# Value tiles 0 and 1 first in QKV, the projection evicted by ScalarE and its residual added by GpSimd, both images' values transposed by VectorE

**Profiler page.** The page is one execution under the profiler, slowest core; times in us unless marked ns, Lnnn a source line. Parts: engine busy times, 40 slices in busy tenths (PEclk is TensorE's granted clock), DMA queues, the critical chain, the costliest instruction groups (busy, mean ns, idle before and its releaser), DMA issues.

```text
span 4787.4 us, 110617 instructions
## 1 busy us (share of the span) xinstructions
PE 4670.7 (98%) x34818; PEld 4648.6 (97%) x34818; DVE 4298.0 (90%) x11025; ACT 3198.6 (67%) x7877; POOL 988.8 (21%) x1093
## 2 busy tenths in 40 slices
PE   7999999999999999999999999999999999999999
PEld 7999999999999999999999999999999999999999
DVE  8989989889899898998988989989899898898997
ACT  6667676666666666667666666666666766666665
POOL 3212122122121221212212212122121221221211
PEclk9999999999999999999999999999999999999999
DMA  2211112111111121111211111111111121111111
GB/s 72 57 43 53 46 46 59 40 53 51 48 53 38 53 56 43 53 45 46 58 41 53 51 48 53 38 53 56 43 53 44 48 57 42 53 51 48 53 38 49
DMA packets 133100, 238.15 MB, mean 50 GB/s; under 512 B 9858, under 2 KB 69394, under 8 KB 133076
## 3 DMA queue, kind: packets, MB, share of 16 engines
q1 hardware_dynamic: 133076, 237.85, 17.4%
HBM read 140.56 MB, written 97.26 MB: 50 GB/s over the span
## 4 chain that ended last, share of the span: by engine, by line
PE 72%; issue 10%; DVE 10%; ACT 7%; DVEq 1%; DMA 0%; SPq 0%
PE psA L287 23%; PE psA L434 14%; PE psL L287 10%; PE psM L287 8%; PE psM L412 8%; PE psL L412 6%; ACT q_hi L477 6%; DVE q_lo L695 4%; DVE psC L665 3%; PE psL L403 1%; PE psM L403 1%; DVE shared L665 1%; DVE shared L671 1%; ACT vpad L523 1%; PE psA L305 0%
## 5 line engine op out<-in xcount | busy, mean ns | idle before, releaser
L665 DVE SCALAR_TENSOR_TENSOR psC<-vpad,par,psC 128x406 f32<-128x406 f32 x3072 | 1780.9, 630 | 0.0
L540 ACT ACTIVATE probs<-probs,nmax 112x196 f32<-112x196 f32 x1792 | 796.6, 447 | 788.3 <-DVE nmax L732 788.3
L287 PE MATMUL psA<-x_hi,w_lo 128*128 128x392 f32 x2304 | 795.5, 345 | 8.6 <-DVE x_lo L646 8.6
L287 PE MATMUL psA<-x_lo,w_hi 128*128 128x392 f32 x2304 | 788.7, 342 | 0.0
L287 PE MATMUL psA<-x_hi,w_hi 128*128 128x392 f32 x2304 | 787.9, 342 | 0.0
L434 PE MATMUL psA<-qa,shared 105*128 105x196 f32 x4096 | 694.1, 330 | 4.2 <-DVE shared L776 4.2
L434 PEld LDWEIGHTS psA<-qa,shared 105*128 105x128 f32 x4096 | 680.4, 191 | 4.5 <-DVE shared L776 4.5
L695 DVE SCALAR_TENSOR_TENSOR q_lo<-qk,th,q_hi 128x392 fp32r<-128x392 f32 x1024 | 578.6, 617 | 35.1 <-ACT q_hi L477 28.1
L477 ACT ACTIVATE q_hi<-qk,th 128x392 fp32r<-128x392 f32 x1024 | 582.1, 620 | 6.0
L469 ACT ACTIVATE o_hi<-shared 128x392 fp32r<-128x392 f32 x512 | 271.6, 531 | 459.3 <-DVE shared L776 459.3
L287 PE MATMUL psL<-k_hi,q_lo 128*112 128x196 f32 x2048 | 535.4, 261 | 7.1 <-DVE q_lo L695 4.7
(11 more groups left out here) (86 smaller groups left out, 10297.5 us busy)
## 6 DMA issues: line engine op xcount, KB each, us to landing
by_key<-probs SPq DMA_DIRECT2D x256, 224.0 KB, 3.7
qa<-by_key SPq DMA_DIRECT2D x128, 448.0 KB, 4.1
xs<-in_x SPq DMA_DIRECT2D x64, 588.0 KB, 3.8
shared<-in_x SPq DMA_DIRECT2D x64, 588.0 KB, 3.8
out<-shared SPq DMA_DIRECT2D x63, 588.0 KB, 3.1
qa<-in_wqkv SPq DMA_DIRECT2D x3, 768.0 KB, 6.8
stage_wp<-in_wp SPq DMA_DIRECT2D x1, 1536.0 KB, 10.3
probs<-in_ones SPq DMA_DIRECT2D x64, 7.0 KB
```

The source lines that it names most:

```text
L287: last = nc.tensor.matmul(dst, w, r, start=(begin and n == 0), stop=(end and n == 2))
L540: nc.scalar.activation(row, row, ACT.Exp, bias=nmax[:, img, b:b + 1], scale=-1.0, accum_out=rowsum[:, img, b:b + 1]).then_inc(s_exp, 1)
L665: nc.vector.scalar_tensor_tensor(a if tap == 7 else sums, src, taps[:, c, TAPS[tap]:TAPS[tap] + 1], a if tap == 0 else sums, MUL, ADD).the ...
```

**Timings so far.**

| what | value |
|---|---|
| median of three runs | 4788.93 us (4788.69 to 4789.64) |
| the profiled execution | 4789.19 us, span 4787.4 us |
| granted TensorE clock | 0.998 of full speed |
| TensorE busy | 4670.7 us, 98% |
| VectorE busy | 4298.0 us, 90% |
| ScalarE busy | 3198.6 us, 67% |
| GpSimd busy | 988.8 us, 21% |
| DMA | 50 GB/s over the span |

**Task.**

```python
# x: (128, 384, 14, 14) f32; 8 heads, key size 32, value size 128 per head
def ref(x, ...):                                  # called with the group-normalised x
    q = conv1x1_bn(x, qw, qb, q_s, q_t).reshape(B, NH, KD, N).transpose(0, 1, 3, 2)
    k = conv1x1_bn(x, kw, kb, k_s, k_t).reshape(B, NH, KD, N).transpose(0, 1, 3, 2)
    v4 = conv1x1_bn(x, vw, vb, v_s, v_t)          # 1024 channels
    vl = depthwise_conv3x3(v4, lvw)
    vl = (vl + lvb) * lv_s + lv_t
    v = v4.reshape(B, NH, D, N).transpose(0, 1, 3, 2)
    attn = einsum('bhid,bhjd->bhij', q, k) * SCALE + ab[:, BIAS_IDXS]
    attn = softmax(einsum('bhij,gh->bgij', attn, th1w) + th1b)
    attn = einsum('bhij,gh->bgij', attn, th2w) + th2b
    o = einsum('bhij,bhjd->bhid', attn, v)        # back to (B, 1024, 14, 14)
    return conv1x1_bn(relu(o + vl), pw, pb, p_s, p_t)
out = x + ref(group_norm(x, 32))
```

**Patch.** The matmuls of value tiles 0 and 1 come ahead of q and k, and ScalarE's order of evictions, high parts and centre taps is laid out anew. ScalarE evicts the three projection tiles to a new tile `proj` with scale and shift, and GpSimd adds that to the residual in `res`, where it added the shift before; VectorE's three evictions are gone, and TensorE and the group sums wait for ScalarE's. VectorE's two transposes take both images; the stores, the loads back and the copies to head-major order are doubled, and TensorE's 16 transposes with ScalarE's four copies of them are gone. The order of low parts and convolution taps on VectorE changes.

```diff
 PART = VT * BLK
-TURNED = BLOCKS * PART
...
-        x_lo = sb("x_lo", [P, 2, CT, PIX], f32r)
+        x_lo = over("x_lo", [P, 2, CT, PIX])
+        proj = sb("proj", [P, CT, COLS])
...
         turned = probs[:, :, :, :].rearrange("p i b n -> p (i b n)")[:, TURNED_AT:].rearrange(
-            "p (b c n) -> p b c n", b=BLOCKS, c=VT)
-        by_key = nc.dram_tensor("by_key", (BLOCKS * BLK, DH), f32, kind="Internal").ap()
-        raw = qa[:, 2 * RES * HP:2 * RES * HP + 2 * DH].rearrange("p (j n) -> p j n", j=2)
+            "p (i b c n) -> p i b c n", i=2, b=BLOCKS, c=VT)
+        by_key = nc.dram_tensor("by_key", (2, BLOCKS * BLK, DH), f32, kind="Internal").ap()
+        raw = [qa[:, 2 * RES * HP:2 * RES * HP + 2 * DH].rearrange("p (j n) -> p j n", j=2),
+               qk[:, :, :, :].rearrange("p a k n -> p (a k n)")[:, 0:2 * DH].rearrange("p (j n) -> p j n", j=2)]
...
-                for a in range(QUADS):
-                    sp.dma_start(by_key.rearrange("(b r) (a n) -> r a b n", r=BLK, a=QUADS)[:, a, :, :],
-                                 turned[a * BLK:(a + 1) * BLK, :, :, :].rearrange("p b c n -> p b (c n)")
-                                 ).then_inc(s_vt_out, 16)
+                for img in range(2):
+                    for a in range(QUADS):
+                        sp.dma_start(by_key[img].rearrange("(b r) (a n) -> r a b n", r=BLK, a=QUADS)[:, a, :, :],
+                                     turned[a * BLK:(a + 1) * BLK, img, :, :, :].rearrange("p b c n -> p b (c n)")
+                                     ).then_inc(s_vt_out, 16)
...
-                for jc in range(2):
-                    sp.dma_start(raw[0:ROWS, jc, :], by_key[jc * HALF:jc * HALF + ROWS, :]).then_inc(s_raw, 16)
+                for img in range(2):
+                    for jc in range(2):
+                        sp.dma_start(raw[img][0:ROWS, jc, :],
+                                     by_key[img, jc * HALF:jc * HALF + ROWS, :]).then_inc(s_raw[img], 16)
...
-                    pe.wait_ge(s_out, 3 * (t - 1) + 2)
+                    pe.wait_ge(s_pout, 3 * (t - 1) + 1)
...
-                for m in range(4):
-                    if m >= 2:
-                        pe.wait_ge(s_qk_sb, 4 * t + m - 1)
-                    elif not first:
+                for m in range(2):
+                    if not first:
                         pe.wait_ge(s_add, 8 * t - 1 + m)
-                    qkv_tile(m, m).then_inc(s_qk_mm, 1)
+                    qkv_tile(m, 4 + m).then_inc(s_v_mm, 1)
                     if first and m == 0:
                         bias_table()
-                for m in range(VT):
-                    if m >= 2:
+                for m in range(4):
+                    if m < 2:
+                        pe.wait_ge(s_v_sb, VT * t + m + 1)
+                    else:
+                        pe.wait_ge(s_qk_sb, 4 * t + m - 1)
+                    qkv_tile(m, m).then_inc(s_qk_mm, 1)
+                for m in range(2, VT):
+                    if m >= 4:
                         pe.wait_ge(s_v_sb, VT * t + m - 1)
                     else:
-                        pe.wait_ge(s_qk_sb, 4 * t + 3 + m)
+                        pe.wait_ge(s_qk_sb, 4 * t + m + 1)
                     qkv_tile(m, 4 + m).then_inc(s_v_mm, 1)
...
-                            pe.wait_ge(s_out, 3 * (t - 1) + 3)
+                            pe.wait_ge(s_pout, 3 * (t - 1) + 2)
...
-                def bank_free(use):
-
+                for use, (img, n) in enumerate(USES):
                     if use < 4:
                         pe.wait_ge(s_score, 28 * t + 22 + 2 * use)
-                        return
-                    i, what, n = USES[use - 4]
-                    if what == "vt":
-                        pe.wait_ge(s_vt_sb, 6 * t + 2 + n + 1)
                     else:
-                        pe.wait_ge(s_mix_sb, 14 * t + 7 * i + n + 1)
-
-                for use, (img, what, n) in enumerate(USES):
-                    bank_free(use)
-                    if what == "vt":
-                        jc, cg = divmod(n, 2)
-                        for c in range(4):
-                            at_ = PITCH + 1 + img * PITCH * PITCH + jc * HALF
-                            mm = nc.tensor.transpose(mix_bank(use)[:, c * P:(c + 1) * P],
-                                                     vpad[:, 4 * cg + c, at_:at_ + HALF], ident[:, :])
-                        mm.then_inc(s_vt_mm, 1)
-                    else:
-                        pe.wait_ge(s_exp, 28 * t + 14 * img + 2 * n + 2)
-                        pe.wait_ge(s_mixw, 8 * t + 4 * img + group(2 * n + 1) + 1)
-                        bank = mix_bank(use)[:, 0:4 * HP].rearrange("p (j g b i) -> p j g b i", j=2, g=NH, b=2)
-                        for jc in range(2):
-                            for b in range(2):
-                                mm = nc.tensor.matmul(bank[:, jc, :, b, :],
-                                                      probs[0:HP + 1, img, 2 * n + b, jc * HALF:(jc + 1) * HALF],
-                                                      mixw[0:HP + 1, img, 2 * n + b, :].rearrange("p (g i) -> p g i", g=NH),
-                                                      start=True, stop=True)
-                        mm.then_inc(s_mix_mm, 1)
+                        pe.wait_ge(s_mix_sb, 14 * t + use - 3)
+                    pe.wait_ge(s_exp, 28 * t + 14 * img + 2 * n + 2)
+                    pe.wait_ge(s_mixw, 8 * t + 4 * img + group(2 * n + 1) + 1)
+                    bank = mix_bank(use)[:, 0:4 * HP].rearrange("p (j g b i) -> p j g b i", j=2, g=NH, b=2)
+                    for jc in range(2):
+                        for b in range(2):
+                            mm = nc.tensor.matmul(bank[:, jc, :, b, :],
+                                                  probs[0:HP + 1, img, 2 * n + b, jc * HALF:(jc + 1) * HALF],
+                                                  mixw[0:HP + 1, img, 2 * n + b, :].rearrange("p (g i) -> p g i", g=NH),
+                                                  start=True, stop=True)
+                    mm.then_inc(s_mix_mm, 1)
                 if first:
                     pe.wait_ge(s_wplo, 1)
                 else:
-                    pe.wait_ge(s_out, 3 * t + 1)
+                    pe.wait_ge(s_pout, 3 * t)
                 if not last:
                     pe.wait_ge(s_ab, t + 2)
 
                 for img in range(2):
-                    pe.wait_ge(s_vt_sb, 6 * t + 4 * img + 2)
+                    pe.wait_ge(s_vt_sb, 4 * t + 2 * img + 2)
                     pe.wait_ge(s_mix_sb, 14 * t + 7 * img + 7)
...
-            def head_major(t, jc):
-                act.wait_ge(s_raw, 32 * (t + 1))
-                nc.scalar.copy(vt[0:HALF, 0, jc, :].rearrange("p (c a n) -> p c a n", c=VT, a=QUADS),
-                               raw[0:HALF, jc, :].rearrange("p (a c n) -> p c a n", a=QUADS, c=VT)
+            def head_major(t, img, jc):
+                act.wait_ge(s_raw[img], 32 * (t + 1))
+                nc.scalar.copy(vt[0:HALF, img, jc, :].rearrange("p (c a n) -> p c a n", c=VT, a=QUADS),
+                               raw[img][0:HALF, jc, :].rearrange("p (a c n) -> p c a n", a=QUADS, c=VT)
                                ).then_inc(s_vt_sb, 1)
 
+            def projected(t, m):
+
+                act.wait_ge(s_proj_mm, 3 * (t - 1) + m + 1)
+                nc.scalar.activation(proj[:, m, :], psA[:, m % 2, 0:COLS], ACT.Identity, bias=p_t[:, m:m + 1],
+                                     scale=p_s[:, m:m + 1]).then_inc(s_pout, 1)
+
             def step(t, first, last):
...
-                between_qk = {m: [(mixed_high, 0, 2 * m), (mixed_high, 0, 2 * m + 1)] for m in range(4)}
-                between_v = {0: [(key_high, 0)], 1: [(key_high, 1), (conv_centre, 0)], 2: [(conv_centre, 1)],
-                             3: [(mixed_high, 1, 0), (mixed_high, 1, 1)], 4: [(mixed_high, 1, 2), (mixed_high, 1, 3)],
-                             5: [(mixed_high, 1, 4), (mixed_high, 1, 5)], 6: [(mixed_high, 1, 6), (mixed_high, 1, 7)],
-                             7: [(conv_centre, 2), (conv_centre, 3)]}
-                for m in range(4):
...
+                if first:
+                    act.wait_ge(s_zero, 1)
+                else:
+                    act.wait_ge(s_turned, 2 * t)
+                    act.wait_ge(s_conv, 64 * t)
+                values(0)
+                if not first:
+                    act.wait_ge(s_olo, 8 * t)
+                conv_centre(t, 0)
+                values(1)
+                conv_centre(t, 1)
+                if first:
+                    act.wait_ge(s_wlo, CT)
+                else:
+                    act.wait_ge(s_qlo, 16 * t)
+                    act.wait_ge(s_av_mm, 8 * t)
+                query_or_key(0)
+                mixed_high(t, 0, 0)
+                mixed_high(t, 0, 1)
+                query_or_key(1)
+                mixed_high(t, 0, 2)
+                if not first:
+                    act.wait_ge(s_logit_mm, 14 * t)
```

(145 more changed lines are left out.)

5 lines of the change are left out of this document (1 added, 4 removed).

**Effect.** Faster: a run takes 2.8% less time than it did.

The kernel with the change takes 4652.2 us (4652.12 to 4653.7), the kernel before 4789.0 us: a ratio of 0.9715 (95% interval 0.9698 to 0.9732), 137 us faster. The forecast was 4606 us with a range of 4582 to 4665 us; the gain is 137 us where 183 us were forecast.

The account below looks back on a forecast made before the run. TensorE, busy 98% of the span, was taken to set the time: 4789 - 113 (transposes) - 80 (group-sum wait) = 4596 us, plus about 10 us for VectorE stalls, gave 4606 us, range 4582 to 4665 us.

Parts of the forecast that it names:

- 16 transposes a pair: TensorE's transposes of the second image's values go: four blocks of 0.44 us, 1.76 us a pair, 113 us over 64 pairs.
- the wait of the small group-sum matmul: TensorE waits 1.3 us for VectorE's eviction of the second projection tile; moved to ScalarE, the 80.5 us should go.
- stalls behind a late VectorE: About 10 us added for small stalls of VectorE around the low parts of q and the last convolutions.
- just balanced: VectorE's 67.6 us busy plus 3.4 us idle behind attention-value matmuls make 71 us, against about 71 us a pair.
- GpSimd's add: GpSimd gets three adds near 1.03 us each instead of three cheaper ones, and is busy 21%.
- VectorE's busy time: VectorE loses three evictions of 0.615 us while its two transposes double: net +0.4 us, to about 67.6 us a pair.
- the doubled transposes: VectorE's two transposes, taking both images' values, double from 1.11 us.
- the way to a slower kernel: Late doubled transposes and stores hold up logits or scores, over 3 us a pair, about 4830 us; chance of slower 0.06.
- ScalarE kept up: ScalarE, busy 67%, adds two 1.06 us copies and three evictions against four copies; its mixing stretch should fit 10.7 us.

**Why the prediction was right, and which term was too small.**

**Main cause of the gain.** TensorE was busy nearly all the time, and the change takes two things off its path. One is its 16 transposes a pair of the second image's values, 1.76 us a pair by the trace of before, 113 us over 64 pairs. The other is the wait of the small group-sum matmul for the eviction of the second projection tile, 80.5 us. With VectorE still doing the evictions, but early, and both images' values transposed by VectorE, the kernel took 4594.7 us, against 4789 - 113 - 80 = 4596 us. That kernel has the new order of QKV and of ScalarE's work too, and no run separates the transposes from the order; but TensorE had no other regular wait that an order could end. With the projection part alone (ScalarE evicts, GpSimd adds the residual) on the kernel before, it took 4716.0 us: 73 us less, 7 us short of the 80.5. The two terms were read rightly, and so was the direction; the measured 4652.2 us lies inside the forecast of 4582 to 4665 us.

**The term that was too small.** The prediction allowed 10 us for stalls behind a late VectorE; the whole change is 57.5 us slower than the same kernel with the projection part undone. In its trace TensorE stands once a pair at the third block of attention-value matmuls, waiting for VectorE's first sum: 0.66 us by its matmuls, 0.96 us by its weight loads. Over 62 pairs the weight loads wait 59 us more than at the one wait at the start, which is the 57.5 us.

**What that wait is made of.** The time follows one stretch, VectorE's way from its last score to its first attention-value sum:

| kernel | taps and evictions behind the last score | the two first taps | last score to first sum | weight loads wait, a pair | time |
|---|---|---|---|---|---|
| projection part undone (VectorE evicts, early) | 28 and 1 | 1.18 us | 15.96 us | none | 4594.7 us |
| the residual adds cut to one column | 30 | 1.20 us | 16.52 us | 0.46 us | 4621.8 us |
| two taps moved ahead of the scores | 28 | 2.32 us | 16.56 us | 0.49 us | 4622.1 us |
| the change | 30 | 1.69 us | 17.03 us | 0.96 us | 4652.2 us |
| adds 0 and 1 moved into the scores | 30 | 1.68 us | 17.02 us | 0.95 us | 4652.3 us |
| third add moved ahead | 30 | 1.69 us | 17.03 us | 0.96 us | 4654.3 us |

Half a microsecond there is 30 us in the run. Two parts make the change's 17.03 us: it leaves 30 taps behind the last score, where the kernel before had 28 and an eviction, and GpSimd's third add runs beside the two first taps and stretches them by 0.5 us.

**The step of the argument that failed.** The prediction compared busy time and idle time of VectorE over a whole pair (67.6 + 3.4 = 71 us, "just balanced"). That sum does not say where the slack lies. On the stretch that decides, VectorE had this much in the kernel before, at its first sum:

```profile
2465.48 0.57 DVE L776 TENSOR_TENSOR shared<-psA,shared 128x392 f32<-128x392 f32 x1 [0.88 <-PE psA L434]
```

TensorE's 1.76 us of transposes lay within the same stretch, so taking them out used up the slack before VectorE was given any more work: with the projection part undone the first sum comes just in time. Most of the other idle time counted in the 3.4 us is spent between the later sums (0.29 us each), at TensorE's pace. Ahead of the scores, on the other hand, VectorE has time to spare. It waits 0.69 us a pair for logits in the score stretch of the changed kernel; with adds 0 and 1 moved away from the low parts of q, those took 2.72 us in place of 3.50, VectorE waited 0.53 us more for logits, and the kernel took 4652.3 us, no less. Time saved ahead of that wait cannot be carried over it, and what lies behind it decides. So moving two taps ahead of the scores, with no work saved, was worth 30 us.

**GpSimd's add was priced for GpSimd only.** 1.03 us was expected and 1.04 us measured, and GpSimd has room. What it does to VectorE was left out. VectorE's busy time was to rise by 0.4 us a pair and rose by 1.7 us (4298.0 to 4405.2 us over 64), although the doubled transposes added no more than the evictions took away (118.2 against 118.1 us busy). With the residual adds cut to one column it was 4339.7 us: the adds are 65.5 of the 107 us. The low part of q fell from 677 to 629 ns and the first tap from 718 to 659 ns. The doubled stores of the values are not the reason: they are still there with the projection part undone, where the two first taps took 1.18 us. The trace of before held the sign of it already: a `k_lo` operation on GpSimd ran beside one first tap, which took 0.86 us where the mean is 670 ns.

```profile
2411.49 1.03 POOL L834 TENSOR_TENSOR k_lo<-qk,k_hi 128x392 fp32r<-128x392 f32 x1 [0.38 <-ACT k_hi L481]
...
2412.11 0.86 DVE L665 SCALAR_TENSOR_TENSOR psC<-vpad,par,shared 128x406 f32<-128x406 f32 x1 [2.46 <-ACT shared L464]
```

The Trainium skill states the rule in its page "SBUF — State Buffer", section "Who interferes with whom": an instruction of VectorE with two inputs in SBUF contends with one of GpSimd that reads SBUF, and one with at most one such input, outside VectorE's two-port modes, does not. The traces here agree on both halves: the low parts and first taps (two SBUF inputs) are stretched beside GpSimd's adds, and 12 taps with their running sum in PSUM take 6.66 us beside GpSimd's 2.69 us of `x_lo`, as they took 6.65 us in the kernel before with GpSimd idle beside nearly all of them.

**What held besides.** The doubled transposes took 2.03 us each. Nothing waited for the low parts of q or for the doubled stores in the loop, so the way to a slower kernel did not open; by the prediction's own sum its 4830 us would have needed some 3.7 us a pair, as 3 us would only have given the gain back. ScalarE kept up: its mixing stretch had 14 blocks of matmuls at 0.77 us, at the same pace as before, with the two copies more in it.

**The part that did not pay.** The projection part is worth 73 us on the kernel before, where the second eviction came late, and costs 57.5 us on top of the values part, where evictions two operations apart leave no such wait. That the wait belonged to the order and not to the engine was not seen. How the change would do with both repairs, two taps moved and no add beside the first taps, was not run.

**What to carry to other kernels.**

Judge a second-busiest engine not by its sum over the loop but stretch by stretch, between the points where it waits for the busiest one: work ahead of such a wait is free, work behind it is on the path. Before an operation is given to an idle GpSimd, look at which VectorE operations with two SBUF inputs will run beside it, and after moving one look again, since what follows it slides. When a wait disappears through a new engine, try first whether the old engine could have done the same work earlier.

**What was not expected of the hardware.**

- An add of 1.04 us on GpSimd cost VectorE 0.5 us where it met two first taps and 0.77 us where it met five low parts of q. GpSimd can pay as well: its `k_lo` took 1312 ns beside a VectorE at work on low parts, where it had taken 1031 ns beside a mostly waiting one, and with two taps moved ahead of the scores the third add, which then began beside the first taps, took 1.36 us in place of 1.04 us.
- The mixing weights, also an operation of two inputs on GpSimd, stretch the first taps as the add does (1.69 us for two, with the third add moved ahead), and do nothing to taps that read their running sum from PSUM (8 taps in 4.40 us).
- The doubled stores and loads of the values, from 50 to 77 GB/s over the span, left no wait once a pair in the list of waits: one wait of 1.1 us for `qa` in the run.
